# Stencil matmuls in the rounded f32 format, a residual by transposes, and new orders of the engines

**Trace summary.** The page is one execution under the profiler, slowest core; times in us unless marked ns, Lnnn a source line. Parts: engine busy times, 40 slices in busy tenths (PEclk is TensorE's granted clock), DMA queues, the critical chain, the costliest instruction groups (busy, mean ns, idle before and its releaser), DMA issues.

```text
span 2134.2 us, 43070 instructions
## 1 busy us (share of the span) xinstructions
PE 2016.0 (94%) x13272; PEld 1639.2 (77%) x13272; DVE 1387.4 (65%) x4453; ACT 1364.3 (64%) x3651; POOL 1418.0 (66%) x1194
## 2 busy tenths in 40 slices
PE   4699999999999999999999999999999999999986
PEld 4478777887777787877788777778787778787764
DVE  3767666667767666767666766766776766676541
ACT  1576666667666667666666666666766666666651
POOL 0557766677766677776667776667777666777643
PEclk9899999999999999999999999999999999999998
DMA  5243333333343333333233333332333323333310
GB/s 195 102 147 122 132 122 99 127 107 120 132 141 108 108 101 133 125 132 122 95 123 116 120 132 137 104 117 97 127 135 132 122 95 113 125 120 132 127 57 11
DMA packets 113031, 251.28 MB, mean 118 GB/s; under 512 B 19426, under 2 KB 83170, under 8 KB 96610
## 3 DMA queue, kind: packets, MB, share of 16 engines
q1 hardware_dynamic: 109506, 246.64, 33.7%
q10 hardware_dynamic: 3488, 4.19, 0.6%
HBM read 242.42 MB, written 8.39 MB: 118 GB/s over the span
## 4 chain that ended last, share of the span: by engine, by line
PE 80%; DVE 7%; issue 6%; DVEq 3%; ACT 2%; POOLq 1%; POOL 0%; DMA 0%; ACTq 0%; SPq 0%
PE G L226 21%; PE G L220 18%; PE ST L198 10%; PE G L205 5%; PE G L212 5%; PE ST L234 5%; PE C L242 3%; PE G L256 3%; PE G L266 3%; PE G L267 3%; PE G L198 2%; DVE edge L374 1%; DVE inv_wide L366 1%; DVEq L375 1%; PE G L259 1%
## 5 line engine op out<-in xcount | busy, mean ns | idle before, releaser
L386 POOL TENSOR_TENSOR bias<-mask_far,bias 128x512 f32<-128x512 f32 x512 | 689.1, 1365 | 15.4 <-POOLq L174 15.4
L281 ACT ACTIVATE probs<-probs,neg_max 128x256 f32<-128x256 f32 x1024 | 508.9, 499 | 218.2 <-DVE neg_max L344 207.2
L344 DVE CUSTOM_DVE_ANT_0 probs<-ST,bias 128x256 f32<-128x256 f32 x1024 | 382.7, 416 | 231.2 <-PE ST L234 229.8
L198 PE MATMUL ST<-ident,probs 128*128 128x128 f32 x2048 | 275.8, 275 | 3.1 <-ACT probs L281 2.7
L198 PEld LDWEIGHTS ST<-ident,probs 128*128 128x128 f32 x2048 | 236.2, 141 | 50.3 <-issue 25.3
L389 POOL TENSOR_TENSOR prod<-coef,y 128x512 f32<-128x512 f32 x192 | 252.3, 1314 | 32.7 <-issue 23.0
L220 PE MATMUL G<-hT,w_ex 128*128 128x256 f32 x1024 | 237.2, 385 | 18.3 <-ACT hidden L287 17.5
L381 POOL TENSOR_TENSOR rstdB<-varB,consts 128x2 f32<-128x2 f32 x96 | 67.7, 705 | 256.9 <-POOLq L174 256.7
L220 PE MATMUL G<-hT,w_ff 128*128 128x256 f32 x1024 | 236.9, 380 | 1.1 <-ACT hT L274 1.1
L226 PE MATMUL G<-w_ex,hidden 128*128 128x256 f32 x1024 | 235.9, 385 | 0.0
L220 PEld LDWEIGHTS G<-hT,w_ex 128*128 128x128 f32 x1024 | 189.3, 190 | 58.0 <-ACT hidden L287 30.3
(11 more groups left out here) (162 smaller groups left out, 3601.2 us busy)
## 6 DMA issues: line engine op xcount, KB each, us to landing
bias<-in_fside SPq DMA_DIRECT2D x128, 1024.0 KB, 4.8
w_ex<-in_L_cond_Wo SPq DMA_DIRECT2D x32, 1024.0 KB, 5.7
w_ex<-in_L_cond_Wi SPq DMA_DIRECT2D x32, 1024.0 KB, 7.5
ex_rows<-in_ex_rows SPq DMA_DIRECT2D x32, 384.0 KB, 6.7
xT<-in_xT SPq DMA_DIRECT2D x32, 256.0 KB, 2.8
x<-in_x SPq DMA_DIRECT2D x32, 256.0 KB, 2.7
out<-res SPq DMA_DIRECT2D x32, 256.0 KB, 2.2
w_ff<-in_L_cond_W ACTq DMA_DIRECT2D x2, 1024.0 KB, 11.8
```

What stands on the lines that cost most here:

```text
L198: last = pe.transpose(dst[:, c, r * P:(r + 1) * P], src[:, r, c * P:(c + 1) * P], ident[:, :])
L281: return act.activation(p, p, ACT.Exp, scale=-1.0, bias=neg_max[:, h % 2, r, h:h + 1], accum_out=denom[:, r, column(h):column(h) + 1])
L344: return dve.tensor_tensor_reduce(out=probs[:, h % RING, r, :], in0=ST[h % HEADS_PER_GROUP][:, r, :], in1=bias[:, h // HEADS_PER_GROUP % B ...
L386: return pool.tensor_tensor(out=t, in0=mask_far[:, :, :], in1=t, op=ALU.subtract)
```

**Starting point.**

| what | value |
|---|---|
| time, median of 3 runs | 2137.23 us (2135.46 to 2137.25) |
| profiled execution, its own time | 2136.06 us |
| its span in the trace | 2134.2 us, mean granted clock 0.988 |
| busy over the span | PE 2016.0 us (94%), POOL 1418.0, DVE 1387.4, ACT 1364.3 |
| chain that ended last, by engine | PE 80%, DVE 7%, issue 6%, DVEq 3%, ACT 2% |
| stretch 1000 to 1062.7 us: busy | PE 61.34, POOL 43.83, DVE 42.47, ACT 42.19, clock 1.00 |
| stretch 0 to 120 us: PE busy | 72.52 |
| stretch 2000 to 2134 us: PE busy | 104.97 |

**Reference program.**

```python
# L0: two matmuls between whole-sample norms, modulated by a condition
h = silu(scale * layer_norm(x) + shift) @ W_in + b_in
x = silu(scale * layer_norm(h) + shift) @ W_out + b_out + x
# L1: attention, 16 heads of 16, a bias of [256, 256] for each head, then a feed-forward of 1024
x = ln(x) * (1 + scale) + shift
x = x + softmax(q @ k.T / 4 + bias, masked) @ v @ Wo + bo
x = x + gelu2(ln(x) * g2 @ W1 + b1) @ W2 + b2
# L2: an expert of width 1024, chosen by the sample, then a norm
y = norm(gelu(x @ Wi[e] + bi[e]) @ Wo[e] + bo[e] + x) * g[e] + be[e]
# L3: one step of finite differences on the field f = y, in both directions
df = -grad(A * f) + 0.5 * grad2(B * f)
out = maximum(f + df * dt, 0)
```

**Patch.**

1. `stencil`: the two difference matrices are rounded once, at the start, to the format `float32r`. Each of the two fields is split in two parts of that format: ScalarE copies the field (which rounds it), and DVE subtracts the copy from the field. TensorE multiplies both parts, 16 matmuls of 128x256 for a sample instead of 8.
2. `residual`: the matmuls against the identity become transposes with `is_transpose` in the same PSUM bank, all ahead of the wait for the attention's result.
3. The orders of all engines are new, the cut between the stages among them: the feed-forward of L1 now stands in the stage before, and the loads of the expert's weights stand later.

```diff
-        firstT, secondT = sb("firstT", [CH, SEQ]), sb("secondT", [CH, SEQ])
+        firstT, secondT = sb("firstT", [CH, SEQ], f32r), sb("secondT", [CH, SEQ], f32r)
+        first_parts, second_parts = sb("first_parts", [2, CH, DIM], f32r), sb("second_parts", [2, CH, DIM], f32r)
...
+        def residual(pe, dst):
+
+            for r in range(CH):
+                for c in range(CH):
+                    last = pe.matmul(dst[:, r, c * P:(c + 1) * P], x1T_kept_sb[:, c, r * P:(r + 1) * P], ident[:, :], is_transpose=True,
+                                     start=r == 0 and c == 0, stop=False, skip_group_check=True)
+            return last
+
         def projection(pe, dst):
 
             for r in range(CH):
                 for g in range(HALVES):
-                    last = pe.matmul(dst[:, r, :], attnT[:, g, r * P:(r + 1) * P], w_o[:, g, :], start=g == 0, stop=g == HALVES - 1)
-                    if g == 0:
-                        for c in range(CH):
-                            pe.matmul(dst[:, r, c * P:(c + 1) * P], x1T_kept_sb[:, c, r * P:(r + 1) * P], ident[:, :], start=False, stop=False)
+                    last = pe.matmul(dst[:, r, :], attnT[:, g, r * P:(r + 1) * P], w_o[:, g, :], start=False, stop=g == HALVES - 1, skip_group_check=True)
             return last
 
         def stencil(pe, dst):
 
+            terms = [(m, t, k) for k in range(CH) for m, t in ((firstT, first_parts), (secondT, second_parts))]
             for r in range(CH):
-                for k in range(CH):
-                    pe.matmul(dst[:, r, :], firstT[:, k, r * P:(r + 1) * P], diff[:, 0, k, :], start=k == 0, stop=False)
-                    last = pe.matmul(dst[:, r, :], secondT[:, k, r * P:(r + 1) * P], prod[:, 2, k, :], start=False, stop=k == CH - 1)
+                for n, (m, t, k) in enumerate(terms):
+                    for a in range(2):
+                        last = pe.matmul(dst[:, r, :], m[:, k, r * P:(r + 1) * P], t[:, a, k, :], start=n == 0 and a == 0, stop=n == 3 and a == 1)
             return last
...
# TensorE's order
             if tail is not None:
-                pe.wait_ge(attnT_ready, 2)
+                residual(pe, G[2])
+                pe.wait_ge(attnT_ready, 1)
                 projection(pe, G[2]).then_inc(proj_done, 1)
...
+            if last is not None:
+                pe.wait_ge(second_parts_ready, 1)
+                stencil(pe, G[2]).then_inc(stencil_done, 1)
...
# ScalarE's order
+            if last is not None:
+                act.wait_ge(inner_ready, 1)
+                act.activation(first_parts[:, 0, :, :], diff[:, 0, :, :], ACT.Copy).then_inc(first_high_ready, 1)
...
+                act.wait_ge(prod_second, 1)
+                act.activation(second_parts[:, 0, :, :], prod[:, 2, :, :], ACT.Copy).then_inc(second_high_ready, 1)
...
# DVE's order
+                dve.wait_ge(first_high_ready, 1)
+                dve.tensor_tensor(out=first_parts[:, 1, :, :], in0=diff[:, 0, :, :], in1=first_parts[:, 0, :, :], op=ALU.subtract)
...
+                dve.wait_ge(second_high_ready, 1)
+                dve.tensor_tensor(out=second_parts[:, 1, :, :], in0=prod[:, 2, :, :], in1=second_parts[:, 0, :, :], op=ALU.subtract).then_inc(second_parts_ready, 1)
...
# SyncE's order: the expert's loads now follow the fourth load of the bias
-                sp.dma_start(w_ex2[:, :, :], d["L2_cond_Wo"][one, :, :].rearrange("a (c p) n -> p (a c) n", p=P)).then_inc(ex2_loaded, 16)
...
                 sp.dma_start(bias[:, 1, :, :, :], side("fside", attention, 3)).then_inc(bias_loaded3, 16)
                 settle(sp, bias_free1, 1)
+            if tail is not None:
+                one = expert_of(sp, tail)
+                sp.dma_start(w_ex1[:, :, :], d["L2_cond_Wi"][one, :, :].rearrange("a (c p) n -> p (a c) n", p=P)).then_inc(ex1_loaded, 16)
+                one = expert_of(sp, tail)
+                sp.dma_start(w_ex2[:, :, :], d["L2_cond_Wo"][one, :, :].rearrange("a (c p) n -> p (a c) n", p=P)).then_inc(ex2_loaded, 16)
...
# at the start, on ScalarE
+                def stencils():
+                    act.wait_ge(stencil_loaded, 16 * 2)
+                    act.activation(firstT[:, :, :], s_first, ACT.Copy)
+                    act.activation(secondT[:, :, :], s_second, ACT.Copy)
+                    act.drain().then_inc(stencil_ready, 1)
```

More of the change, by code:

```diff
@@ L458, in tensor_body @@
         def tensor_body(pe, front, attention, tail, last):
[L460 to L484, removed]
             if attention is not None:
                 pe.wait_ge(act2_ready, 1)
[L487 to L490, removed]
+                row_major(pe, G[1], gate, w_out).then_inc(mm2_done, 1)
                 settle(pe, act2_ready, 1)
-            if attention is not None and again(last):
-                settle(pe, stencil_read, 1)
             if tail is not None:
@@ L496, in tensor_body @@
                 transposes(pe, ST[0], probs[:, 0, :, :]).then_inc(probsT_done, 1)
+            if last is not None:
+                pe.wait_ge(ex1_loaded, 16)
+                pe.wait_ge(x3T_ready, 1)
+                hidden_part(pe, G[0], w_ex1, x3T, 0).then_inc(ex1_done, 1)
+                settle(pe, x3T_ready, 1)
+                settle(pe, ex1_loaded, 16)
+            if tail is not None:
                 pe.wait_ge(exp_done, 10)
                 transposes(pe, ST[1], probs[:, 1, :, :]).then_inc(probsT_done, 1)
[L499 to L503, removed]
                 pe.wait_ge(exp_done, 11)
                 transposes(pe, ST[2], probs[:, 2, :, :]).then_inc(probsT_done, 1)
+            if again(last):
+                pe.wait_ge(stencil_read, 1)
+            if last is not None:
+                hidden_part(pe, G[2], w_ex1, x3T, 1).then_inc(ex1_done, 1)
+            if again(last):
+                settle(pe, stencil_read, 1)
+            if attention is not None:
+                pe.wait_ge(mm2_read, 1)
+            if last is not None:
+                hidden_part(pe, G[1], w_ex1, x3T, 2).then_inc(ex1_done, 1)
+            if attention is not None:
+                settle(pe, mm2_read, 1)
+            if tail is not None:
                 pe.wait_ge(exp_done, 12)
@@ L508, in tensor_body @@
             if last is not None:
[L509 to L514, removed]
-                pe.wait_ge(ex_hidden_ready, 1)
[L516 to L522, removed]
+                pe.wait_ge(ex_hidden_ready, 1)
+                hidden_part(pe, G[2], w_ex1, x3T, 3).then_inc(ex1_done, 1)
             if tail is not None:
@@ L537, in tensor_body @@
                 pe.wait_ge(ex_hidden_ready, 3)
+            if attention is not None:
+                pe.wait_ge(xn_ready, 1)
+                transposes(pe, G[2], x0).then_inc(x1T_done, 1)
+                settle(pe, xn_ready, 1)
+            if last is not None:
+                pe.wait_ge(ex_hidden_ready, 3)
                 output_part(pe, G[1], w_ex2, 0, 1)
@@ L620, in tensor_body @@
                 scores(pe, 1).then_inc(scores_done, 1)
-            if last is not None:
-                pe.wait_ge(inner_ready, 1)
+            if tail is not None:
+                pe.wait_ge(hidden_ready, 3)
+                output_part(pe, G[1], w_ff2, 0, 0)
             if front is not None:
                 pe.wait_ge(moments2_ready, 1)
-            if last is not None:
-                stencil(pe, G[0]).then_inc(stencil_done, 1)
-                settle(pe, inner_ready, 1)
-            if front is not None:
-                pe.wait_ge(moments2_ready, 1)
@@ L637, in tensor_body @@
-            if tail is not None:
-                pe.wait_ge(xn2_ready, 1)
-                transposes(pe, G[1], xn2).then_inc(hT_done, 1)
-                settle(pe, xn2_ready, 1)
-            if attention is not None:
-                values(pe, 0)
                 pe.wait_ge(exp_done, 5)
                 transposes(pe, ST[0], probs[:, 4, :, :]).then_inc(probsT_done, 1)
+            if tail is not None:
+                output_part(pe, G[1], w_ff2, 1, 0)
+                output_part(pe, G[1], w_ff2, 1, 1).then_inc(ff2_done, 1)
@@ new lines, in tensor_body @@
+                pe.wait_ge(exp_done, 7)
+                transposes(pe, ST[2], probs[:, 6, :, :]).then_inc(probsT_done, 1)
+                pe.wait_ge(exp_done, 8)
+                transposes(pe, ST[3], probs[:, 7, :, :]).then_inc(probsT_done, 1)
+                values(pe, 0)
+                pe.wait_ge(probsT_ready, 2)
+                scores(pe, 2).then_inc(scores_done, 1)
+            if last is not None:
+                pe.wait_ge(second_parts_ready, 1)
+                stencil(pe, G[2]).then_inc(stencil_done, 1)
+                settle(pe, second_parts_ready, 1)
@@ L778, in scalar_body @@
+            if tail is not None:
+                pe.wait_ge(x3_ready, 1)
+                transposes(pe, G[0], x3).then_inc(x3T_done, 1)
+                settle(pe, x3_ready, 1)
+            if attention is not None:
+                values(pe, 1)
+        def scalar_body(act, front, attention, tail, last):
```

(218 more changed lines are left out.)

494 lines of the change are left out of this document (142 added, 352 removed).

**After the run.** Run time went down by 3.9%.

The kernel after takes 2052.91 us (median of 4 runs, 2052.13 to 2053.84) against 2137.14 us before (median of 4 runs), a ratio of 0.9608 (95% interval 0.9591 to 0.9624). The profiled execution took 2052.13 us, with a span of 2050.3 us. TensorE is busy for 1932.4 us of it, 83.6 us less than before; DVE (1422.6), ScalarE (1416.1) and GpSimd (1462.9) are each busy for 35 to 52 us more.

The account below looks back on a forecast made before the run. The prediction took TensorE to bound the loop: 2137 less 28 us (residual) and 55 us (stencil) gave 2054 us, set at 2050 for a possibly shorter end, with a range of 2015 to 2105 us.

Parts of the forecast that it names:

- The format: Stencil: rounded passes at half the f32 time, about 0.11 us, save 55 us; held three times likelier than no gain.
- almost whole: TensorE, busy some 61.5 of 62.9 us a turn: work it drops comes off the time, barring new waits.
- the residual: Adding the residual on TensorE: 16 f32 matmuls, 1.76 us a sample, become eight transposes, 0.87 us; 28 us saved in all.
- the orders: New orders of all engines: may remove 20 us of TensorE's waits or add as many; counted as nothing.
- The top of the range: Whole kernel: 2105 us, for the case in which the stencil's rounded format gains nothing.
- three to one for the faster format: Stencil: a rounded pass in half the f32 time, saving 55 us, three times likelier than one at f32 pace, saving nothing.
- same: Whole kernel: time unchanged, chance 0.03, beside faster 0.90 and slower 0.07.
- What is added: Two copies on ScalarE and two subtractions on DVE lie on slack; DVE gains under 3 us a turn.
- The end: End of the kernel: the shorter last stage may shorten it, so 2050 us was set instead of 2054.

**Why the total held though two of its terms did not.**

The kernel went from 2137.14 to 2052.91 us (ratio 0.9608, interval 0.9591 to 0.9624); 2050 us was forecast, in a range of 2015 to 2105. The main cause is less work for TensorE, which is busy for 98% of each turn, above all the shorter stencil: with the f32 stencil put back alone the kernel took 2104.59 us, 51.7 us more. The new orders are the second cause: alone they were worth 30.2 us, and without them only 22.2 us of the stencil's gain appeared.

**The format was sized rightly, for the new orders.** The prediction took a rounded pass as half as long as an f32 pass, and 55 us for the stencil. Its 16 passes fell from 3.56 to 2.01 us a sample, and putting the f32 stencil back cost 51.7 us. But the claim that TensorE's saving comes off "almost whole" does not hold for any order: the same 16 passes put into the old order alone, on constant parts and so without the work of splitting the fields, brought 2116.44 us, only 22.2 us less than the kernel before beside it. There the next transposes need a normalised tile from DVE, which came no sooner: they start 0.72 us behind the stencil instead of 0.14 us, and the old waits stayed.

**The step that failed: the residual.** The residual is added by matmuls against the identity, which the change makes transposes. The prediction counted 16 such instructions a sample, saved half of them, and took 28 us. The trace before has 256 in 32 samples, eight each, and the one after four each, so the work saved is 0.44 us a sample and 14 us in all. Even this did not reach the time: with the residual put back to matmuls the kernel took 2054.57 us, 1.7 us more and inside the interval. The work filled idle time instead. TensorE waits shortly afterwards for the normalised input of the feed-forward, which waits for a small GpSimd step (the inverse deviation) that comes 8.66 us behind the same earlier step either way; the wait was 0.54 us a turn with transposes and none with matmuls.

**The second miss: the orders, counted as nothing.** The prediction let the new orders remove 20 us of TensorE's waits or add as many, and put them at zero. With the f32 stencil and the matmul residual both put back, the new orders alone took 2105.24 us against 2135.48 us of the kernel before beside it, 30.2 us less. TensorE's idle time fell from 1.36 to 0.65 us a turn, and the same matmuls count as 0.40 us less busy. The longest of the old waits, 0.55 us a turn for a result of ScalarE in the expert's first product, is gone where the new order puts transposes ahead of the matmuls that need it. The others, 0.41 us each for two results of DVE, are gone too. DVE steps that touch SBUF alone became half as long: the edges (326 to 159 ns) and the spread inverses (460 to 249 ns), which stand ahead of the attention's result, and the normalising step (889 to 439 ns), on which TensorE waited once the stencil was short. The Trainium skill, SBUF — State Buffer, section Who interferes with whom, says that some DVE instructions between SBUF tiles, those with two SBUF inputs among them, and GpSimd hold a shared pair of ports in turn, and that the later one waits for the whole instruction. The traces agree as far as they go: two normalising steps took 1.72 us beside GpSimd products and 0.73 us with GpSimd idle, and a variance step of DVE took 0.85 us in the kernel after, where it starts 0.21 us into a GpSimd step, and 0.34 us with the residual by matmuls, where it starts 0.71 us into it; both times the two ended together. No run here takes the new orders apart, so how the 30 us divide between what TensorE now does ahead of its waits and DVE's shorter steps is not shown.

**The two misses cancel, by luck.** The residual was 26 us too high and the orders 30 us too low, which is why 2050 came so near. The top of the range has the same luck: 2105 us was meant for a format that gains nothing, and the kernel with the f32 stencil put back took 2104.59 us, but by the orders and not by the residual. One chance does not fit the odds beside it: three to one for the faster format leaves one in four for no gain, about 1.3% below the kernel before by the prediction's own terms (2137 less 28), and yet "same" got 0.03. The parts do not add up either: the format alone brought 22 us, the orders alone 30 us, both with the residual 84 us. The surplus of some 30 us matches the part of the format's gain that stayed out in the old order (51.7 less 22 us).

**What is added does lie on slack.** The prediction gave DVE under 3 us a turn for two subtractions. They take 1.0 and 1.2 us, and DVE's busy time is 43.8 us of 60.3 in a turn. Without the copies and the subtractions the kernel took 2056.32 us, no gain. The end, for which the forecast set a few microseconds, gave 2.2 us.

**How near the next bound is.** With half of the stencil's passes left out the kernel took 2041.21 us: of 0.95 us less work in a turn, 0.41 us came off. The rest came back as waits, 0.36 us for ScalarE's exponentials and 0.20 us more for DVE's spread inverses. TensorE still bounds the turn, but other engines stand close behind.

**What to carry to other kernels.**

Count a group's instructions per sample from its count in the trace before you multiply, and look at what TensorE waits for next: work saved just ahead of a wait that another engine paces is not saved. A format that shortens a burst and an order that moves waits should be tried together, as each alone can show much less than its part of the sum. And a chain that ends last can name an engine that is not the bound: here it named GpSimd, yet 1.51 us of work given back to TensorE cost 1.47 us a turn.

**What the runs showed of the hardware.**

A pass of 256 columns in the rounded f32 format took 0.12 us in the dense burst at a granted clock of 1.00, against 0.215 us for each of the two passes of an f32 matmul, so a split product with twice the matmuls cost 0.56 of the f32 one (2.01 to 3.56 us). The last stencil runs behind 18.3 us without TensorE work, and before behind 13.7 us, at a granted clock of 0.56, near the lower of the two levels (1.2 GHz); after, then before:

```profile
2042.70:2046.30 3.60, 3.56 (x16) 3.36 (x16) 0.91 (x2) 0.00 (x0) 2.38 (x2) 0.56 0.00 0
```

```profile
2122.40:2129.20 6.80, 6.62 (x16) 5.03 (x16) 0.00 (x0) 0.00 (x0) 6.07 (x6) 0.56 0.00 0
```

Both formats slow down much alike there: 3.56 and 6.62 us busy for the bursts that take 2.01 and 3.56 us in the turn, 1.8 and 1.9 times as long.
